# Stage ends and the output stage of a graph network kernel: tanh in place, normalisation shared by three engines, stores issued by SyncE

## The diff under test

Weights that were loaded at the end of stage A are loaded in stage P. At the end of stage P the last tiles' variance, scales and half of the last normalisation are done by VectorE in another order and place. Early in stage B two loads of edges wait for the first transposes. In stage Q the gathered sums are scaled in place (so a gather waits for the transposes that read its slot), and three more tiles of h stay on chip. In stage R the tanh is written in place (so a load of h waits for the transposes), one of four normalisations a tile moves from ScalarE to GpSimd, part of the last tile's to VectorE, and the stores move from ScalarE's queue to SyncE's, with a lag of 5 tiles in the list that has the loads. A buffer and a set of semaphores at the sorting of the lists are merged away.

```diff
@@ stage A, SyncE
                 sp.wait_ge(a_xt, ET * C)
                 for t in range(4):
                     sp.dma_start(p1_x[:, t, :, :], node_rows(x, t, False)).then_inc(p_x[t], 16)
-                for dest, w in ((wl, w_loop), (wi, w_in), (idft_sb, idft_t)):
-                    sp.dma_start(dest[:, :, :], chunks(w)).then_inc(loaded_w, 16)
...
@@ stage P, SyncE
+                for dest, w in ((wl, w_loop), (wi, w_in), (idft_sb, idft_t)):
+                    sp.dma_start(dest[:, :, :], chunks(w)).then_inc(loaded_w, 16)
...
                 with sp.If(sp.value_load(unsorted[0:1, 0:1]) > 0):
@@ stage P, ScalarE
-                    for j in range(J):
+                    for j in range(J // 2 if w.last else J):
...
                     act.wait_ge(p_y, w.t + 1)
+                    if w.last:
+                        act.wait_ge(p_nb, NT + 1)
                     act.dma_start(node_rows(x1, w.t, w.last), yo[0:n, w.slot(4), :, :]).then_inc(p_st[w.slot(4)], 16)
 
-                unrolled(NT, [(0, clear), (2, copy_spectrum), (2, copy_xt), (5, root), (6, normalise), (7, store_x1)])
...
+                unrolled(NT, [(0, clear), (2, copy_spectrum), (2, copy_xt), (5, root_late), (7, store_x1),
+                              (6, normalise), (5, root_last)])
                 all_stored(act, p_st, NT)
@@ stage P, VectorE
-                unrolled(NT, [(1, add_max), (2, variance), (1, relu_add), (3, scales), (1, statistics),
-                              (0, fold_edges)])
+                def normalise_half(w):
+                    if not w.last:
+                        return
+                    s = w.slot(2)
+                    dve.wait_ge(p_nb, w.t + 1)
+                    need(dve, p_st[w.slot(4)], w.t // 4 * 16)
+                    for j in range(J // 2, J):
+                        a = v.tensor_scalar(out=yo[0:TP, w.slot(4), j, :], in0=res[0:TP, w.slot(4), j, :],
+                                            scalar1=rs[0:TP, s, j:j + 1], scalar2=nb[0:TP, s, j:j + 1],
+                                            op0=ALU.mult, op1=ALU.add)
...
+                              (1, scales_last), (1, normalise_half)])
 
         p1_mem.close()
 
@@ stage B, SyncE
+                        if w.t in (1, 2):
+                            sp.wait_ge(b_xt, w.t)
                         need(sp, b_ef, others(w.t - 3) * 2)
@@ stage Q
-        MORE = tuple(range(9, NT - 4, 20))
+        MORE = tuple(range(9, NT - 4, 12))
...
             ag = sb("ag", [P, 4, J, D], at=mem)
...
-                    need(pool, q_nrm, w.t - 3)
+                    need(pool, q_h, (w.t - 3) * C)
...
                     for j in range(J):
-                        a = v.tensor_scalar(out=an[0:n, w.slot(2), j, :], in0=ag[0:n, w.slot(4), j, :],
+                        a = v.tensor_scalar(out=ag[0:n, w.slot(4), j, :], in0=ag[0:n, w.slot(4), j, :],
                                             scalar1=norm_node[0:n, ds(w.t * J + j, 1)], scalar2=None, op0=ALU.mult)
@@ stage R, SyncE
-                        sp.wait_ge(r_th, w.t - 3)
+                        sp.wait_ge(r_bk, w.t - 3)
                         sp.dma_start(hs[:, s, :, :].rearrange("p c n -> p (c n)"),
                                      h_t[u:u + 1, :, :].rearrange("o p n -> (o p) n")).then_inc(r_h[s], 16)
                     sp.wait_ge(r_sum, (w.t - 3) * 2)
                     sp.dma_start(x_ring[:, s, :, :], node_rows(x1, u, False)).then_inc(r_x[s], 16)
 
-                unrolled(NT, [(0, load)])
+                def store(w):
+                    n = TP if w.t == 0 else P
+                    sp.wait_ge(r_y, w.t + 1)
+                    sp.wait_ge(r_yp, w.t + 1)
+                    if w.last:
+                        sp.wait_ge(r_nb, NT + 1)
+                    sp.dma_start(node_rows(out, tile_of(w), w.t == 0), yo[0:n, w.slot(4), :, :]).then_inc(r_st[w.slot(4)], 16)
+
+                unrolled(NT, [(0, load), (5, store)])
+                all_stored(sp, r_st, NT)
 
             @block.scalar
             def _(act):
@@ stage R, ScalarE
-                    need(act, r_bk, w.t - 1)
                     for m in range(C):
-                        a = nc.scalar.activation(part(th[:, w.slot(2), :, :], m, n), part(source, m, n),
+                        a = nc.scalar.activation(part(source, m, n), part(source, m, n),
...
-                    for j in range(J):
+                    for j in range(J // 2 if w.last else J - 1):
...
                     a.then_inc(r_y, 1)
 
-                def store(w):
-                    n = TP if w.t == 0 else P
-                    act.wait_ge(r_y, w.t + 1)
-                    act.dma_start(node_rows(out, tile_of(w), w.t == 0), yo[0:n, w.slot(4), :, :]).then_inc(r_st[w.slot(4)], 16)
-
-                unrolled(NT, [(0, squash), (4, normalise), (5, store)])
-                all_stored(act, r_st, NT)
+                unrolled(NT, [(0, squash), (4, normalise)])
@@ stage R, TensorE
-                        mm = transpose_back(th[:, w.slot(2), :, :], ps_y[:, w.slot(2), :, :], c, n)
+                        mm = transpose_back(h_tile(tile_of(w)), ps_y[:, w.slot(2), :, :], c, n)
@@ stage R, VectorE
+                    need(dve, r_yp, w.t - 3)
...
-                unrolled(NT, [(1, add), (3, shift), (2, statistics), (2, variance)])
+                def normalise_half(w):
+                    if not w.last:
+                        return
+                    dve.wait_ge(r_nb, w.t + 1)
+                    need(dve, r_st[w.slot(4)], w.t // 4 * 16)
+                    for j in range(J // 2, J - 1):
+                        a = v.tensor_scalar(out=yo[:, w.slot(4), j, :], in0=res[:, w.slot(4), j, :],
+                                            scalar1=rs[:, w.slot(2), j:j + 1], scalar2=nb[:, w.slot(2), j:j + 1],
+                                            op0=ALU.mult, op1=ALU.add)
+                    a.then_inc(r_nb, 1)
...
+
+                unrolled(NT, [(1, add), (3, shift), (2, statistics_late), (2, variance_late), (1, statistics_last),
+                              (1, variance_last), (3, normalise_half)])
 
@@ stage R, GpSimd
                     nc.gpsimd.tensor_tensor(out=rs[0:n, s, :], in0=ve[0:n, s, :], in1=mhalf[0:n, :],
...
+                def normalise_last(w):
+                    n = TP if w.t == 0 else P
+                    s, j = w.slot(2), J - 1
+                    slot_free(pool, r_st, w)
+                    pool.wait_ge(r_nb, w.t + 1)
+                    nc.gpsimd.tensor_scalar(out=yo[0:n, w.slot(4), j, :], in0=res[0:n, w.slot(4), j, :],
+                                            scalar1=rs[0:n, s, j:j + 1], scalar2=nb[0:n, s, j:j + 1],
+                                            op0=ALU.mult, op1=ALU.add).then_inc(r_yp, 1)
+
+                unrolled(NT, [(0, rsqrt), (1, normalise_last)])
 
```

More of the change, by code:

```diff
@@ L140, in gnn_kernel @@
         ptr = sb("ptr", [P, NQ], I32)
-        has_edges = sb("has_edges", [P, NQ])
         norm_node = sb("norm_node", [P, NQ])
@@ L354, in gnn_kernel @@
         o_moved = sem("o_moved")
-        o_near = sem("o_near")
         o_lists = sem("o_lists")
@@ L372, in _ @@
                     flat = [t.rearrange("n o -> (n o)") for t in sorted_lists]
-                    sp.dma_start(d_now[:, :], flat[1][1:1 + EP].rearrange("(r c) -> r c", c=D)).then_inc(o_near, 16)
-                    sp.dma_start(d_before[1:ER, :], flat[1][D:EP].rearrange("(r c) -> r c", c=D)).then_inc(o_near, 16)
-                    sp.dma_start(d_before[0:1, 1:D], flat[1][1:D].rearrange("(r c) -> r c", r=1)).then_inc(o_near, 16)
+                    sp.dma_start(d_now[:, :], flat[1][1:1 + EP].rearrange("(r c) -> r c", c=D)).then_inc(o_lists, 16)
+                    sp.dma_start(d_before[1:ER, :], flat[1][D:EP].rearrange("(r c) -> r c", c=D)).then_inc(o_lists, 16)
+                    sp.dma_start(d_before[0:1, 1:D], flat[1][1:D].rearrange("(r c) -> r c", r=1)).then_inc(o_lists, 16)
                     for n in range(3):
@@ L469, in _ @@
                                     op0=ALU.add).then_inc(o_rank, 1)
-                    dve.wait_ge(o_lists, 3 * 16)
+                    dve.wait_ge(o_lists, 6 * 16)
                     v.tensor_copy(out=floats[:, :, :, :], in_=ints[:, :, :, :]).then_inc(o_t, 1)
-                    dve.wait_ge(o_near, 3 * 16)
                     dve.wait_ge(masks_stored, 2 * 16)
@@ L894, in load_x @@
                     sp.dma_start(p1_x[0:n, w.slot(4), :, :], node_rows(x, w.t, w.last)).then_inc(p_x[w.slot(4)], 16)
+                for dest, w in ((wl, w_loop), (wi, w_in), (idft_sb, idft_t)):
+                    sp.dma_start(dest[:, :, :], chunks(w)).then_inc(loaded_w, 16)
+                for c in range(C):
+                    win = bass.AP(loop_rel2.tensor, c * P, [[1, P], [1, D]])
+                    sp.dma_start(hankel[:, c, :], win).then_inc(loaded_w, 16)
+                sp.dma_start(dft_sb[:, :, :], dft).then_inc(loaded_w, 16)
+                sp.dma_start(sig[:, :], sigma).then_inc(loaded_w, 16)
```

(76 more changed lines are left out.)

## The program it belongs to

```python
x, src, dst, edge_attr                    # x (50000, 256), 25000 edges sorted by dst, all float32
deg_isqrt = maximum(segment_sum(1, dst, 50000), 1) ** -0.5
# first layer
e = relu((x[dst] - x[src]) @ theta_w.T + theta_b + x[src] @ phi_w.T + phi_b)
m = segment_max(e, dst, 50000)            # 0 where a node has no edge
x = layernorm(x + m)
# second layer
loop_msg = ccorr(x, loop_rel) @ w_loop    # ccorr: circular correlation of rows
msg = ccorr(x[src], edge_attr) @ w_in
h = segment_sum(msg, dst, 50000) * deg_isqrt[:, None] + w_bias + loop_msg
h = (h - mean(h, 0)) * rsqrt(var(h, 0) + 1e-5) * bn_gamma + bn_beta
x = layernorm(x + tanh(h))
```

## The kernel as it stood

| | us |
|---|---|
| median of 3 runs | 2138.93 (2134.51 to 2139.01) |
| profiled execution | 2134.58 |
| its span in the trace | 2132.4 |

### Its profile

How to read it: one execution, slowest core, us unless ns; L and a number is a source line. 1 busy time by engine, 2 the same in 40 slices (tenths; PEclk the granted TensorE clock), 3 DMA queues, 4 the chain that set the end, 5 groups by cost and what they waited for, 6 DMA issues and landing times. The chain is left out here.

```text
span 2132.4 us, 32605 instructions
## 1 busy us (share of the span) xinstructions
PE 1802.1 (85%) x9434; PEld 1382.7 (65%) x9434; DVE 1728.2 (81%) x4114; ACT 1279.2 (60%) x2267; POOL 1403.5 (66%) x1457
## 2 busy tenths in 40 slices
PE   6999988989999994999999969998999986555554
PEld 4788867877777773555555557777777775444443
DVE  7999977887888884899999967666776677888887
ACT  3666647877888783233233324444444447999998
POOL 6777747777777775777777637777777773333333
PEclk9999989999999997999999989999999997555555
DMA  4777768888787774566656547666665655999998
GB/s 130 223 223 224 223 213 252 265 257 244 246 238 236 240 233 149 184 194 203 189 179 207 176 144 238 216 209 209 191 208 186 202 168 183 417 409 409 406 414 326
DMA packets 191516, 504.49 MB, mean 237 GB/s; under 512 B 40080, under 2 KB 64686, under 8 KB 191384
## 3 DMA queue, kind: packets, MB, share of 16 engines
q1 hardware_dynamic: 81548, 226.25, 33.9%
q10 hardware_dynamic: 53388, 189.26, 22.2%
q0 software_dynamic: 56448, 87.51, 15.1%
HBM read 381.11 MB, written 188.48 MB: 267 GB/s over the span
## 5 line engine op out<-in xcount | busy, mean ns | idle before, releaser
L489 POOL DMA_INDIRECT ag<-agg_rows,ptr x392 | 392.7, 1002 | 151.2 <-issue 117.4
L489 POOL DMA_INDIRECT mg<-max_rows,ptr x392 | 393.1, 1003 | 141.6 <-issue 113.8
L928 PE MATMUL p_ps_a<-w_dst,p_xt_sb 128*128 128x256 f32 x1568 | 366.0, 388 | 15.2 <-ACT p_xt_sb L957 14.1
L1350 PE MATMUL q_ps_h<-q_xt,w_h 128*128 128x512 f32 x1176 | 325.0, 412 | 50.1 <-DVE an L1427 50.0
L928 PEld LDWEIGHTS p_ps_a<-w_dst,p_xt_sb 128*128 128x128 f32 x1568 | 295.4, 193 | 69.8 <-issue 17.1
L523 PE MATMUL ps_y<-ident,th 128*128 128x128 f32 (+1 forms) x784 | 190.2, 424 | 150.2 <-ACT th L1518 148.6
L1350 PEld LDWEIGHTS q_ps_h<-q_xt,w_h 128*128 128x128 f32 x1176 | 209.2, 191 | 100.4 <-issue 63.8
L523 PEld LDWEIGHTS ps_y<-ident,th 128*128 128x128 f32 (+1 forms) x784 | 152.0, 221 | 188.1 <-ACT th L1518 187.9
L489 POOL DMA_INDIRECT b_xs_sb<-x,src_cols x196 | 203.1, 1036 | 69.6 <-issue 52.2
L489 POOL DMA_INDIRECT xs<-in_x,src_cols x196 | 199.2, 1016 | 70.6 <-issue 58.1
L1427 DVE TENSOR_SCALAR an<-ag,norm_node 128x256 f32<-128x256 f32 x392 | 120.2, 368 | 135.5 <-DMA ag<-agg_rows,ptr 135.4
(11 more groups left out here) (154 smaller groups left out, 3695.0 us busy)
## 6 DMA issues: line engine op xcount, KB each, us to landing
x_ring<-x SPq DMA_DIRECT2D x191, 512.0 KB, 7.6
p_x<-in_x SPq DMA_DIRECT2D x97, 512.0 KB, 4.8
x<-yo ACTq DMA_DIRECT2D x97, 512.0 KB
out<-r_yo ACTq DMA_DIRECT2D x97, 512.0 KB, 6.7
h_t<-hs ACTq DMA_DIRECT2D x66, 512.0 KB, 3.0
hs<-h_t SPq DMA_DIRECT2D x66, 512.0 KB, 9.2
max_rows<-rows ACTq DMA_DIRECT2D x49, 512.0 KB, 3.4
agg_rows<-b_rows_sb ACTq DMA_DIRECT2D x49, 512.0 KB, 5.2
```

The costliest lines, as they stand in the source:

```text
L489: nc.gpsimd.indirect_dma_start(out=dest[:, w.slot(4), j, :], out_offset=None, in_=table, in_offset=bass.IndirectOffsetOnAxis(ap=cols[:, w. ...
L928: mm = nc.tensor.matmul(ps_a[0:n, w.slot(2), j, :], xt[:, w.slot(2), c, j * P:j * P + n], w_dst[:, c, :], start=(c == 0), stop=(c == C - 1))
L1350: nc.tensor.matmul(part(ps_h[:, s, :, :], m, n), w_h[kw][:, c, m * P:(m + 1) * P], part(xt[kx][:, s, :, :], c, n), start=(k + c == 0), sto ...
```

## On the chip

Change in run time: +3.4%.

The change made the kernel slower: 2210.14 us in the median (2207.72 to 2215.6) against 2138.97 us, a ratio of 1.0336, 95% interval 1.0321 to 1.035. The profiled execution has a span of 2205.8 us, 73.4 us more than before.

A forecast was written before the change was run, and what follows sets the result against it. It took ScalarE and DMA to bound the last stage: 3.97 us a tile against 3.45 adds 51 us, less 10 for stage ends and 10 for tiles without loads of h, about 31 us slower: 2170 us, range 2125 to 2215.

The forecast's parts named there:

- the one forecast: Output stage: SyncE's store of tile T-5 waits for its normalisation and delays the loads of tile T+1; 51 us more.
- the landing of h: Output stage: load of h behind a store, 3.0 + 1.3 + 0.4 = 4.7 us, with collisions say 5.0.
- ScalarE's work on one tile: Output stage: 3.45 us a tile less one normalisation of 0.52 us leaves 2.93 us.
- The tiles of h kept on chip: Output stage: a third of the tiles have no load of h, by estimate some 10 us saved.
- The earlier ends of stages: Stages that gather rows: they end earlier, by estimate saving some 10 us.
- bound twice: Last stage before: ScalarE busy 97.28 of 100 us and DMA share 1.02 at 413 GB/s, 3.45 us a tile.
- one normalisation a tile: Last stage: one of ScalarE's four normalisations a tile removed, 0.52 us.
- the rival in which h lands quickly: Last stage: h lands within 3.5 us, DMA limit gains 10 us beside the ends, 2119 us; chance of faster 0.16.

## Review

### Why the prediction was right in its direction and wrong in its size

The prediction was 2170 us, 31 us slower; it is 71 us slower, at 2210.14 us, near the upper end of the range that was given (2125 to 2215).

**The cause is the one forecast.** The stores of the output moved into SyncE's list of steps at a lag of 5 tiles, behind the loads of a later tile. A store waits there until its rows are normalised, SyncE waits with it, and the loads of the next tiles, whose slots have long been free, go out late (the one that left at 1952.98 us in the trace needed transposes that ended at 1944.64). ScalarE then waits for h: 126.1 us in the output stage after, 5.5 us before. With the store move alone the kernel before took 2224.86 us, 85.7 us longer; with the stores back on ScalarE's queue the changed kernel took 2127.47 us; with the stores left on SyncE and taken two tiles later, 2129.79 us. Neither the tanh in place nor the sharing of one queue is to blame: the kernel with the stores back on ScalarE's queue has its tanh in place, and the one with the stores two tiles later has that and loads and stores on one queue. The Trainium skill, "DMA: Bandwidth & Descriptors", section "Anatomy of one DMA — SWDGE (gpsimd) path", says that DMA engines don't wait on semaphores, and that any such wait happens on the issuing sequencer before dispatch. The section follows DMAs that GpSimd issues, and the stores here are SyncE's; this trace agrees: SyncE waited 201.5 us at the issue of the stores for ScalarE, while the transfers already issued landed faster than before (h in 5.4 us against 9.2).

**The step that failed: the landing of h was put too low.** The model was that two tiles take ScalarE's work on one tile plus the time from the store's release to the landing of h: 2.93 + 5.0 = 7.93 us. The trace shows this chain, and that it takes longer. From the tanh of an even tile to that of the next even tile, 45 times in a row (1798.27 to 2190.83), it is 8.72 us in the mean, 4.36 us a tile; 90 tiles at 4.36 us against 3.45 are 82 us, and the output stage took 80.3 us more. Where the tile in between has a load of h too (16 times), the mean is 8.86 us: 3.0 for ScalarE (1957.86 to 1960.86 for a tanh and three normalisations) and 5.9 in place of 5.0 until h is there, 0.4 of it until the load is issued behind the store. The landing itself has a median of 5.3 us. Over 90 tiles (8.86 - 7.93)/2 us a tile are 42 us, 39 of them the landing with its issue, where 40 were missing in all. That 2.93 came so near to 3.0 is in part luck, as it was taken from 3.45 us, which was not ScalarE's time (see below). The estimate of the landing had been pieced together from a store alone (3.0 us) and a neighbour's transfer at full rate (1.3 us); in the kernel after, the store in front lands in 3.8 us, and the loads of h and x1 behind it in 5.3 and 6.2. How much of this is the store in front and how much the other traffic was not separated.

**The tiles of h kept on chip take no wait out of the chain.** 10 us were taken off because a third of the tiles have no load of h. But these are all odd-numbered (every fourth from 3, and 9, 21 and so on to 93), so every even tile but the first two of the stage has a load of h, and from 1798.27 us on ScalarE waited for each of them (ScalarE in order of time, kernel after):

```profile
1949.57 1.52 ACT L1573 ACTIVATE hs<-hs,bn_shift,bn_scale 128x512 f32<-128x512 f32 x2 [2.60 <-DMA hs<-h_t]
...
1952.48 1.50 ACT L1573 ACTIVATE kept_h<-kept_h,bn_shift,bn_scale 128x512 f32<-128x512 f32 x2
...
1957.86 1.52 ACT L1573 ACTIVATE hs<-hs,bn_shift,bn_scale 128x512 f32<-128x512 f32 x2 [2.40 <-DMA hs<-h_t]
```

The kept tile at 1952.48 starts without a wait, but the even tiles on both sides of it are still 8.29 us apart. With a kept tile in between the mean is 8.65 us (29 times) against 8.86, so the 32 kept tiles gave about 7 us by the means, and 4 by the medians (8.63 and 8.75). Whether keeping tiles of both parities would break the chain was not tried.

**The earlier ends of stages** were put at 10 us; the output stage began 6.9 us earlier in the profiles of before and after. Over the runs with and without the change its start varied by several us (1768.8 to 1780.0 with it, 1781.2 and 1784.0 without), so this size is rough.

**What bounds the kernel before was read wrongly.** The prediction had it bound twice, by ScalarE (97.28 us of 100) and by DMA (share 1.02), and took one normalisation a tile, 0.52 us, as a removal that counts; the rival in which h lands quickly was to gain 10 us in the stage at the DMA limit. With the stores put back on ScalarE's queue, ScalarE's busy time fell to 85.69 us in 100, and the stage took 352.3 us against 351.2: nothing. The limit was a loop: shift, statistics and aggregation on VectorE, then sum and root on GpSimd, then the shift again, 3.44 us. In the changed kernel with the stores two tiles later the stage took 352.2 us; with the shift one tile later as well it took 344.4 us, and with half of the loads of x1 left out it stayed at 352.0. Neither was tried in the kernel before itself, but its chain of waits has the same period (start us, us, what; the 2.11 us of "issue" are VectorE's part of the loop):

```profile
1949.43 0.20 POOL ve L1599
...
1949.71 1.01 POOL r_rs_sb L1603
1950.72 2.11 issue
...
1952.87 0.20 POOL ve L1599
```

GpSimd's sum is back after 3.44 us (1949.43, 1952.87), root after root in the same way, tile by tile, and nothing in it is a transfer or ScalarE's. ScalarE needed 97.28/29 = 3.35 us of it, which is why a busy share of 97% beside a DMA share of 1.02 looked like the bound.

### What to carry to other kernels

An engine that issues DMAs is one list of waits: before a store goes into the list that has the loads, count when the store's data is ready and when the next load's slot is free, and give the store a lag at which its wait no longer holds the loads back (a lag of 5 tiles cost 80 us here; 6 and 7 did not, though SyncE still waited 192.5 and 50.6 us at its stores). Before time is taken off for steps that some tiles skip, see whether the chain that sets the pace runs through those tiles at all. When work is taken off an engine that is nearly full, look in the chain of waits for a loop with a constant period first: a loop over two other engines is no shorter for it. A DMA share of 1.02 did not mean here that the DMA engines were the bound; that was seen by taking bytes away, and by a stage that went faster with the same bytes.

### What the runs showed of the hardware

In this stage the DMA share was a poor measure of the traffic. With the loads of x1 halved, at the same number of packets, traffic fell from 401 to 327 GB/s and the share only from 1.02 to 0.93, and the same share of 1.02 stood beside 399 to 415 GB/s in other runs of the stage.

One queue carried as much as two: 401 GB/s with loads and stores all on SyncE's (the stores two tiles later), 399 GB/s with the stores on ScalarE's, in the same stretch of the output stage. The loop set the pace in both, so neither is a queue's limit; with the shift one tile later one queue carried 415 GB/s. The Trainium skill, "DMA: Bandwidth & Descriptors", section "Issuing engines are not separate DMA queues", says that transfers of all issuing engines run on the same 16 DMA engines and interleave; these two numbers agree. That page adds that issuing from several engines saves only the sequencer's time to initiate a DMA. Here that holds for the bandwidth, but the place of the stores was worth 80 us, by the waits in the issuing list and not by the 0.34 us that an issue takes.

The chain of waits names the last event that fits, which need not be the wait. For the load of h in the kernel after it gives TensorE's transposes as the releaser:

```profile
1954.03 1.83 PE ps_y L520 x8
1955.87 6.37 DMA hs<-h_t
```

SyncE was free for that load only when it had issued the store, 0.39 us after 1955.48, and its own waits for the transposes add up to 11.8 us, none longer than 0.2 us. The transposes awaited there are those of two tiles earlier.
